# Weight folds inside attention 1's first group, own tables for its first and last group, and 64-row tiles for attention 5's maxima

**Trace summary.** The page is one execution under the profiler, slowest core; times in us unless marked ns, Lnnn a source line. Parts: engine busy times, 40 slices in busy tenths (PEclk is TensorE's granted clock), DMA queues, the critical chain, the costliest instruction groups (busy, mean ns, idle before and its releaser), DMA issues.

```text
span 1522.8 us, 28788 instructions
## 1 busy us (share of the span) xinstructions
PE 1463.6 (96%) x12244; PEld 941.6 (62%) x12244; DVE 757.6 (50%) x1591; ACT 651.5 (43%) x1394; POOL 261.4 (17%) x443
## 2 busy tenths in 40 slices
PE   9999899999999999999999999999999999999998
PEld 7665566666555566555676765554566666655576
DVE  1576777777642355111233342323877777852132
ACT  2565565665643433111334432224555454443244
POOL 1434200111000010000122210000245544500000
PEclk9999999999999999999999999999999999999999
DMA  5321000000000200000200000000000000020032
GB/s 165 106 61 40 11 29 2 2 2 2 2 28 1 83 2 1 21 0 0 83 2 1 2 1 28 0 1 7 29 2 2 2 2 2 2 81 0 0 99 62
DMA packets 19562, 36.85 MB, mean 24 GB/s; under 512 B 2058, under 2 KB 17386, under 8 KB 18282
## 3 DMA queue, kind: packets, MB, share of 16 engines
q1 hardware_dynamic: 19434, 35.01, 7.1%
HBM read 33.36 MB, written 1.64 MB: 23 GB/s over the span
## 4 chain that ended last, share of the span: by engine, by line
PE 88%; ACT 5%; DVE 5%; issue 1%; DMA 1%; SPq 0%; DVEq 0%; ACTq 0%
PE psum L456 40%; PE psum L884 11%; PE psum L506 8%; PE psum L642 7%; PE psum L602 6%; ACT probs L1232 3%; PE psum L598 3%; PE psum L541 2%; PE psum L990 2%; PE psum L1018 1%; DVE maxima L1594 1%; PE psum L999 1%; PE psum L1031 1%; PE psum L558 1%; PE psum L572 1%
## 5 line engine op out<-in xcount | busy, mean ns | idle before, releaser
L1594 DVE TENSOR_REDUCE maxima<-psum 100x2 f32<-100x722 f32 (+3 forms) x332 | 245.7, 758 | 114.9 <-PE psum L541 89.5
L456 PE MATMUL psum<-x_resid,weights 128*128 128x400 f32 x832 | 295.0, 504 | 3.6 <-ACT probs L1232 2.2
L456 PEld LDWEIGHTS psum<-x_resid,weights 128*128 128x128 f32 x832 | 157.4, 192 | 119.9 <-issue 6.6
L1232 ACT ACTIVATE probs<-psum 128x800 f32<-128x800 f32 (+3 forms) x224 | 168.0, 787 | 90.1 <-PE psum L602 88.6
L884 PE MATMUL psum<-weights 128*128 128x400 f32 x512 | 174.8, 499 | 0.7 <-DVE maxima L1594 0.7
L456 PE MATMUL psum<-weights,ctx_t 128*128 128x256 f32 (+1 forms) x576 | 157.5, 397 | 1.6 <-ACT ctx_t L1154 0.8
L884 PEld LDWEIGHTS psum<-weights 128*128 128x128 f32 x512 | 97.3, 190 | 75.0 <-DVE maxima L1594 0.8
L506 PE MATMUL psum<-ctx_t,weights 128*128 128x361 f32 x384 | 135.7, 485 | 1.3 <-DVE weights L1869 0.8
L1154 ACT ACTIVATE weights<-psum 128x400 f32<-128x400 f32 (+2 forms) x80 | 37.9, 475 | 205.9 <-PE psum L456 205.8
L456 PEld LDWEIGHTS psum<-weights,ctx_t 128*128 128x128 f32 (+1 forms) x576 | 98.7, 185 | 41.5 <-issue 15.7
L1203 ACT ACTIVATE values<-psum 128x256 f32<-128x256 f32 (+2 forms) x176 | 67.7, 385 | 112.7 <-PE psum L456 77.7
(11 more groups left out here) (171 smaller groups left out, 2063.1 us busy)
## 6 DMA issues: line engine op xcount, KB each, us to landing
weights<-in_w SPq DMA_DIRECT2D x2, 3072.0 KB, 10.3
staged<-in_ctx SPq DMA_DIRECT2D x32, 128.0 KB, 2.1
values<-in_ctx SPq DMA_DIRECT2D x32, 128.0 KB, 2.2
weights<-in_w SPq DMA_DIRECT2D x3, 1024.0 KB, 4.9
weights<-in_src SPq DMA_DIRECT2D x1, 2368.0 KB, 15.3
weights<-in_w SPq DMA_DIRECT2D x1, 2048.0 KB, 8.0
weights<-in_tw SPq DMA_DIRECT2D x2, 1024.0 KB, 5.1
staged<-in_ctx SPq DMA_DIRECT2D x16, 105.0 KB, 2.3
```

The costliest lines, as they stand in the source:

```text
L456: i = nc.tensor.matmul(PS[0:rows, bk, 0:n], lhs, rhs, start=k == 0, stop=k == len(terms) - 1)
L1232: nc.scalar.activation(PT[0:kn, k % PROBS_KEPT, :, 0:n], PS[0:kn, bk:bk + 2, 0:n], ACT.Exp).then_inc(act_results, mark("act", f"{t} p{b} { ...
L1594: nc.vector.reduce_max(top, src, AX).then_inc(dve_results, mark("dve", f"{t} m{b} {j}"))
```

**Timings so far.**

| what | value |
|---|---|
| median of 3 runs | 1518.11 us (1517.72 to 1519.58) |
| the profiled execution, its span | 1524.54 us, 1522.8 us |
| TensorE (PE) busy | 1463.6 us, 96% of the span |
| VectorE (DVE), ScalarE (ACT), GpSimd (POOL) busy | 757.6, 651.5, 261.4 us |
| share of PE in the chain that ended last | 88% |
| L1594 DVE, maxima of 100x722, the largest of four shapes | 332 instructions, mean 758 ns |
| L2098 POOL, unmasked bf16 queries, 128x200 | 48 instructions, mean 528 ns |
| L2132 POOL, one operation of 128x400 in f32 | 46 instructions, mean 1030 ns |
| L541 PE, scores for maxima in c0, c1 and c2 | 448 instructions, mean 351 ns |

**Computes.**

```
q = x @ sa_q_W.T + sa_q_b                                # the same for k, v and for the cross-attention
q = jnp.einsum('bsd,hed->bhse', xq, Wq) + bq[None, :, None, :]
s = jnp.einsum('bhqe,bhke->bhqk', q, k) * (1.0 / math.sqrt(D_MODEL))
w = jax.nn.softmax(s, axis=-1)
o = jnp.einsum('bhqk,bhke->bhqe', w, v)
# layer 2
q = x_norm @ Wq + bq
qh = (q @ Awq + abq).reshape(B, S, H, hd)                # H = 8, hd = 32
scores = jnp.einsum('bshd,bmhd->bhsm', qh, kh) / jnp.sqrt(jnp.asarray(hd, x.dtype))
```

**Modification.** The folds and biases for the later attentions (ck, cv, q2, k2, and the output biases of s0 and c0) are no longer done ahead of s0 but are pieces of s0's first group, which gets a table of its own. The last group gets one too, in which attention 2's opening is spelled out piece by piece. In c2 the queries for T are masked like those for R, in bf16, and both operands take the whole 64-row tile. The load of the feed-forward weights, which overwrite the sources of the folds, moves behind the context loads of the second group.

```diff
-BESIDE_S0 = (("x0 x1", "q0 t t o t", ""), ("q1 o", "w0 w1 o", "y o"), ("k0", "t k1 mu", "center"), ("square t o t o o", "o var o t o t o o", "scale o affine o"))
+BESIDE_S0 = (("x0 x1", "q0 t t t", ""), ("q1", "w0 w1", "y"), ("k0", "t k1 mu", "center"), ("square t t", "var t t", "scale affine"))
+BESIDE_S0_FIRST = (("t", "t foldcv0", "foldck0"), ("foldck1", "t x1 x0", "q0 k0 k1"), ("q1 t", "foldk21 t foldq20", ""), ("t foldcv1 biasso", "foldq21 biasco", "foldk20 t t"))
+BESIDE_S0_LAST = (("t", "t a0 t", ""), ("a1", "w0 w1 b0", "y"), ("", "t mu", "center"), ("square t v0 h0 t v1 h1", "v2 h2 h3 var h4 t h5 t h6 h7", "scale b1 affine u"))
...
         def keys_bf(t, b, i, c, e):
-            rows = head_rows(t, i, e)
+            rows = tile_rows(t, i)
...
         def queries_bf(t, b, i, c, e):
-            return QMH[head_rows(t, i, e), masks_slot(t, b), c, e if ATT[t]["narrow"] else 0, :]
+            return QMH[tile_rows(t, i), masks_slot(t, b), c, e, :]
...
+                    elif piece[:4] == "fold":
+                        name = piece[4:6]
+                        if name == "k2":
+                            pe_fold_k2(pe, m)
+                        else:
+                            pe_fold(pe, (name,), (m,), lin["s0"], lin["s0"])
+                    elif piece in ("biasso", "biasco"):
...
+                        pe_bias(pe, piece[4:], piece[4:], f"d_{piece[4]}v", lin["s0"])
+                    elif piece in ("a0", "a1") and g + 1 == NG:
...
+                        for _ in pe_query(pe, "c0", 0, m, "q"):
+                            pass
+                    elif piece[0] == "b" and g + 1 == NG:
+                        for c in range(DC):
+                            pe_keys(pe, "c0", m, c)
+                    elif piece in ("v0", "v1", "v2") and g + 1 == NG:
+                        pe_vals(pe, "c0", 0, m)
+                    elif piece[0] == "h" and g + 1 == NG:
+                        pe_tops(pe, "c0", 0, m)
+                    elif piece == "u" and g + 1 == NG:
+                        pe_turn(pe, "c0", 0)
...
-            for name, bv in (("so", "d_sv"), ("co", "d_cv")):
-                pe_fold(pe, ("ck", "cv") if name == "so" else ("q2",))
...
-                pe_bias(pe, name, name, bv)
...
-            if not ATT[t]["narrow"]:
+            if ATT[t]["e"] == 1:
                 nc.gpsimd.tensor_tensor(QMH[:, slot, :, 0, :], q, ONES[:, 0:1].unsqueeze(2).broadcast_to([P, DC, S]),
                                         ALU.mult).then_inc(pool_results, mark("pool", f"{t} qh{b}"))
-            if ATT[t]["e"] == 1:
                 return
-            for to, name in ((QMH, "qh"), (QM, "qm")) if ATT[t]["narrow"] else ((QM, "qm"),):
+            for to, name in ((QMH, "qh"), (QM, "qm")):
...
-            if due("fold k21 out"):
-                sp.wait_ge(act_results, at("fold k21 out"))
...
-            load_weights(sp, "ff", WAT["ff1"], w0_in[:, W0_IN["ff"]:W0_IN["ff"] + 2 * F1], 2 * F1, "ff_loaded", "w f0")
             for g in range(NG):
...
+                if g == 1:
+                    if due("fold k21 out"):
+                        sp.wait_ge(act_results, at("fold k21 out"))
...
+                    load_weights(sp, "ff", WAT["ff1"], w0_in[:, W0_IN["ff"]:W0_IN["ff"] + 2 * F1], 2 * F1, "ff_loaded", "w f0")
```

More of the change, by code:

```diff
@@ L761, in pieces_beside @@
             for b in range(g * GB, (g + 1) * GB):
-                for slot in BESIDE_S0[b % GB]:
+                for slot in (BESIDE_S0_FIRST if g == 0 else BESIDE_S0 if g + 1 < NG else BESIDE_S0_LAST)[b % GB]:
                     yield slot.split()
@@ L771, in pe_beside_s0 @@
             rows = context_rows(g)
-            opening = pe_open(pe, "c0") if g + 1 == NG else iter(())
             for slot, pieces in enumerate(pieces_beside(g)):
@@ L779, in pe_beside_s0 @@
                         pe_ctx(pe, *next(rows))
-                    elif piece == "o":
-                        next(opening, None)
+                    elif piece[:4] == "fold":
[5 more added lines that the diff above has]
+                    elif piece in ("biasso", "biasco"):
+                        made = f"bias {piece[4]}v1 out"
+                        if due(made):
+                            pe.wait_ge(dve_results, at(made))
+                        pe_bias(pe, piece[4:], piece[4:], f"d_{piece[4]}v", lin["s0"])
+                    elif piece in ("a0", "a1") and g + 1 == NG:
+                        if due("fold k21 out"):
+                            pe.wait_ge(act_results, at("fold k21 out"))
+                        for _ in pe_query(pe, "c0", 0, m, "q"):
[9 more added lines that the diff above has]
+                        pe_turn(pe, "c0", 0)
                     elif piece[0] == "x" and g + 1 < NG:
@@ L794, in pe_beside_s0 @@
                 yield
-            for _ in opening:
-                pass
         def pe_fill(pe, t, g):
@@ L905, in pe_feed, with pe_fold @@
                     pass
-        def pe_fold(pe, names):
+        def pe_fold(pe, names, halves=range(DC), to=flow, beside=lin[""]):
             for name in names:
@@ L911, in pe_fold, with pe_fold_k2, pe_bias @@
                 o = BIG + f * FOLD_SRC
-                for m in range(DC):
-                    pe_products(pe, flow, f"fold {name}{m}", f"fold {name}{m} out",
+                for m in halves:
+                    pe_products(pe, to, f"fold {name}{m}", f"fold {name}{m} out",
                                 [(WT[:, o + k * D + m * P:o + k * D + (m + 1) * P], WT[:, o + SQ + k * D:o + SQ + (k + 1) * D]) for k in range(DC)], n=D)
-                    pe_products(pe, lin[""], f"bias {name}{m}", f"bias {name}{m} out",
+                    pe_products(pe, beside, f"bias {name}{m}", f"bias {name}{m} out",
                                 [(WT[:, o + SQ + k * D + m * P:o + SQ + k * D + (m + 1) * P], vec(b1, k)) for k in range(DC)], n=1)
-        def pe_bias(pe, name, ww, bv):
+        def pe_fold_k2(pe, m):
+            o = BIG + len(FOLDS) * FOLD_SRC
+            pe_products(pe, lin["s0"], f"fold k2{m}", f"fold k2{m} out",
+                        [(WT[:, o + k * D + m * P:o + k * D + (m + 1) * P], WT[:, o + SQ + k * 64:o + SQ + (k + 1) * 64]) for k in range(DC)], n=64)
+            if m:
+                pe_products(pe, lin["s0"], "bias k2", "bias k2 out",
+                            [(WT[:, o + SQ + k * 64:o + SQ + (k + 1) * 64], vec("bk", k)) for k in range(DC)], n=1, rows=64)
+        def pe_bias(pe, name, ww, bv, ring=lin[""]):
             for m in range(DC):
-                pe_products(pe, lin[""], f"bias {name}{m}", f"bias {name}{m} out", [(w(ww, k, m * P, (m + 1) * P), vec(bv, k)) for k in range(DC)], n=1)
+                pe_products(pe, ring, f"bias {name}{m}", f"bias {name}{m} out", [(w(ww, k, m * P, (m + 1) * P), vec(bv, k)) for k in range(DC)], n=1)
         def pe_gate_downs(pe, g):
@@ L1092, in program_pe @@
                 pe.wait_ge(sems["o_weights_loaded"], at("w o"))
-            for name, bv in (("so", "d_sv"), ("co", "d_cv")):
-                pe_fold(pe, ("ck", "cv") if name == "so" else ("q2",))
-                if due(f"bias {bv[2:]}1 out"):
-                    pe.wait_ge(dve_results, at(f"bias {bv[2:]}1 out"))
-                pe_bias(pe, name, name, bv)
[L1098 to L1102, removed]
-            if due("fold k21 out"):
-                pe.wait_ge(act_results, at("fold k21 out"))
             pe_attention(pe, "s0", iter(()))
@@ L1313, in act_beside_s0 @@
             rows = context_rows(g)
-            opening = act_open(act, "c0") if g + 1 == NG else iter(())
             for pieces in pieces_beside(g):
@@ L1319, in act_beside_s0 @@
                         act_ctx(act, *next(rows))
-                    elif piece == "o":
-                        next(opening, None)
+                    elif piece[:4] == "fold":
+                        n = 64 if piece[4:6] == "k2" else D
+                        act_evac(act, f"fold {piece[4:]}", w(piece[4:6], m, 0, n, n), n=n, func=ACT.Copy)
+                    elif piece in ("a0", "a1") and g + 1 == NG:
+                        if due("biases"):
+                            act.wait_ge(dve_results, at("biases"))
+                        act_query(act, "c0", 0, m, "q")
+                    elif piece[0] == "b" and g + 1 == NG:
+                        for c in range(DC):
+                            act_keys(act, "c0", m, c)
+                    elif piece in ("v0", "v1", "v2") and g + 1 == NG:
+                        act_vals(act, "c0", 0, m)
                     elif piece in ("x0", "x1") and g + 1 < NG:
@@ L1529, in program_act @@
                 pass
[L1530 to L1534, removed]
             nc.scalar.preload_act_table_set("natural_log_exp_and_others")
@@ L1789, in dve_close, with dve_bias, dve_fold_bias @@
             yield
+        def dve_bias(dve, name, n, b2, scale=None, rows=P):
+            if due(f"bias {name}"):
+                dve.wait_ge(products_ready, at(f"bias {name}"))
```

(39 more changed lines are left out.)

**Estimate beforehand.** TensorE was taken to bound the kernel at all three places, so moved work pays only in its idle time. The terms 3 + 0.5 + 1 + 2.5 sum to 7 us, giving 1511 us, range 1505 to 1517 us.

**Effect.** Run time stayed within half a per cent, down by 0.4%.

The changed kernel took 1515.82 us in the median of 20 runs (1511.49 to 1520.39), the kernel before 1520.61 us in 20 runs beside it; the ratio is 0.996 with a 95% interval of 0.9948 to 0.9972. That is 6.1 us less, between 4.3 and 7.9 us. The two medians by themselves are 4.8 us apart, which lies in the interval too: the runs of the kernel before lie mostly near 1518 or near 1524 us, so that their median moves easily.

The account below looks back on a forecast made before the run.

Parts of the forecast that it names:

- First group: In attention 1's first group, moved folds fill most of 3.59 us of TensorE idle time: 3 us.
- Clock: From 40 to 48 us, clock 0.79 loses up to 1.7 us behind one-column products; 0.5 us counted back.
- Last group: From 144 to 176 us TensorE idles 4.3 us; reordered pieces, attention 2's maxima begun earlier, give about 1 us.
- Attention 5: 64-row tiles save 3.2 us on score pairs; 2.5 us counted because GpSimd's mask grows to about 1030 ns.
- The strongest way to the other side: In attention 1, folds in the three-bank ring delay its pieces about 1 us at each of ten; near 1521 us.

**Why the prediction was right or wrong.**

The prediction was 1511 us, 7 us less, with a range of 1505 to 1517 us. Faster was right, and 1515.82 us lies in the range, near its upper end; beside runs of the kernel before that were 2.5 us slower than the first three, the gain was 6.1 us (4.3 to 7.9). That the sum came so close is partly luck. Its terms for the first group, the last group and attention 5 were 6.5 us and measured 3.3 to 3.5 us; what made up for it is 1.6 us from a cause that it did not contain, and runs that differ by chance in their clock.

The main cause of the measured outcome is the move of the folds: with it alone the kernel took 1518.17 us, a ratio of 0.9976 (0.9962 to 0.9991), 3.6 of the 6.1 us. In the traces this is 1.75 us in the first group and 1.6 us in later parts of the kernel, where the move shifted products to other PSUM banks.

- **First group, 3 us of filled idle time.** The step was that folds three times as long as the idle time would fill it but for some waits in the ring of banks. Mis-sized. At full clock the first group took 47.63 us with the folds ahead of it (in the run where only the banks were changed, the one trace of six with this order and no drop there) and 45.88 us with the folds inside, 1.75 us less. The waits for VectorE's maxima did fall, from 3.3 to 1.1 us, but 1.2 us of new waits opened at the first sequence: while the first maxima rows and exponentials were made, TensorE had been busy with the block of folds, and now it has nothing to do.
- **Clock, 0.5 us back.** Too small for this place, and taken as a fixed cost where it is partly chance. In five of six traces with the folds ahead there is a drop near the first sequence (24 to 45 us), in neither of the two with the folds inside; one such drop costs 1.3 us (19.25 against 17.98 us for the first sequence). That the move of the folds is what took it away is not shown: the sixth trace had none with the folds ahead. Over the whole kernel the mean granted clock was 0.9951 in 35 runs of the kernel before and 0.9958 in 20 runs of the changed one, which is about 1 us at 1.45 us per 0.001; but another 19 runs of the kernel before had 0.9942, so this size is not clear of the scatter between sets of runs. The 8.8 us between the two profiled spans are more than the runs show because the first trace has six drops and the second three, not counting its last few microseconds.
- **Last group, 1 us by another order.** The step took the table for a reordering. In TensorE's program it moves one turned row of context and nothing else, and with it alone the ratio was 0.9996 (0.9978 to 1.0013); its stretch, the 13th sequence, shows 0.3 to 0.5 us, of which 0.32 us is a shorter wait ahead of the scores (1.80 for 2.12 us). Most of the idle time that the step wanted to fill stayed: in the 14th to 16th sequences the new table alone changed nothing, and attention 2's opening got 0.7 us shorter by the banks.
- **Attention 5, 2.5 us.** The step was 3.2 us saved by tiles of the same rows as R's, less 0.7 us for GpSimd's longer mask. The mechanism was right on both sides: with 64-row tiles the pair behind R takes 0.15 us for 0.28, and the longer mask costs. The saving was also right in TensorE's busy time, 228.28 for 231.49 us, but TensorE's idle time grew by 0.7 us, so that the tiles save 2.5 us (243.27 against 240.74 us, both with the longer mask); the prediction had no term for that. The mask costs 1.3 us and not 0.7, though it grew by less than forecast, from 0.51 to 0.85 us; the 1030 ns were the row of another operation. VectorE's small operations of the scan are held until a mask ends and the gate products wait for them, 9.5 us in all for 8.7, and the scores wait 0.3 us for the mask itself. With attention 5 alone its stretch went from 241.99 to 240.74 us, 1.25 us less; with GpSimd's mask alone it grew to 243.27 us.
- **Not foreseen: the banks.** Taking the folds out of two rings of PSUM banks and putting them into a third shifted the bank of every later product that takes its bank from one of the three. With only the ring counters moved and not one instruction changed, attention 2's opening took 16.17 for 16.87 us, the feed-forward part behind attention 3 took 148.03 for 149.55 us, and two others 0.2 and 0.4 us more: 1.6 us less in all, about as much as the first group gained. No experiment kept the old banks with the folds moved, but all four stretches came out the same within 0.01 us whether the folds were moved or only the counters.

At the same clock the terms are 1.75 for the first group, 1.6 for the banks, 1.2 for attention 5 and 0.3 to 0.5 for the moved row, or about 5 us, inside the measured interval of 4.3 to 7.9 us. The remaining 1 us, to the 6.1 us, would fit the clock, but the runs are too few to tell it from chance.

The strongest way to the other side, that the ring of three banks makes attention 1's own pieces wait about 1 us for each of ten folds and biases, did not come: in the first group of the changed kernel TensorE waits 2.52 us in all, less than before, and the new 1.2 us at the first sequence are for VectorE's maxima rows and ScalarE's exponentials of the attention itself.

What stays open: with the banks alone the kernel took 1517.85 us, a ratio of 0.997 (0.9958 to 0.9983), at least 1 us below what its stretches explain. Its mean granted clock was higher, 0.9959 against 0.9942 in 19 runs of the kernel before, but eight runs do not tell whether the banks make drops rarer or the sample was lucky. Nor was it tried what brings the drop near 138 us, present in seven of eight traces and absent from that of the changed kernel.

**What to carry to other kernels.**

Work moved into waits pays the idle time that it fills, less the latencies that it covered where it stood; look at what follows the old place, too. Where buffers are handed out in turn from a ring, moving work between rings changes every later assignment in them: compare the assignments, not only the order of instructions, and cut the traces at the same instructions to see stretches change in which nothing was edited. Where the clock drops by chance, take the value of a change from stretches without a drop, since one pair of profiles can be off by several microseconds.

**What the runs showed of the hardware.**

- The same program has a varying number of clock drops: six and three of about 3.4 us each at 0.5 in two traces of the kernel before, and a span from 1516.2 to 1526.2 us over 35 of its runs. Outside the drops a stretch repeats within 0.05 us.
- The same short waits stood ahead of a drop and of none: near 294 us TensorE had waited 0.75 and 0.37 us in both traces, and its clock went from 1.00 to 0.5 in one of them. The drop near 39 us came behind 10.88 us in which it had not waited at all, in products of which many have one column.
- Two score products of 361 columns take the same time with 32 and with 64 rows (L541, a mean of 351 and 353 ns in the kernel before). What differs is the row count against the product ahead: 0.28 us in the chain behind a 64-row product where they have 32 rows, 0.15 us where they have 64.
- A GpSimd operation of 0.85 us stretched a VectorE operation of 0.19 us to 0.77 us.
